# Pair distances and neighbour sums in one block, with the first rows fetched early and the row blocks taken from the middle

## The chip, the cores and the metric

The kernel runs on one core of one Trainium2 chip. Its time is the device time of one execution in microseconds (us). Smaller is better.

## What is computed

Four graph layers are applied to 3125 nodes with 64 features each, over 103,125 edges. The change touches only the attention of the first (hyperbolic) layer. For every edge (row, col) it needs a distance between two node vectors, a softmax over the edges of a row, and a weighted sum of the neighbours' vectors:

```python
e = -2.0 / sqrt_c0 * jnp.arctanh(jnp.clip(sqrt_c0 * rn, 1e-08, CLIP))
e_max = jax.ops.segment_max(e, row, num_segments=N)
ex = jnp.exp(e - e_max[row])
denom = jax.ops.segment_sum(ex, row, num_segments=N)
attention = ex / (denom[row] + 1e-16)
...
att_log_h = jax.ops.segment_sum(weighted, row, num_segments=N)
```

The kernel does this densely. It forms the distance of every pair of nodes (3200 x 3200 after padding) and multiplies by a matrix `counts` that says how many edges join a pair.

## The kernel before

Everything is tiled in blocks of 128 nodes: `NBK` is 25 blocks, `NP` is 3200 columns, `HALF` is 12. Two functions follow one another, each with a block of its own (a block is a piece of program for all engines; it ends with a barrier of the five engines).

`pair_distances` (line 768) walks over n = 0 to 24. TensorE makes the products of row block n with all columns (`products`, L868). VectorE clips the 13 column blocks that the row block owns (n to n+12, cyclic; `clip`, L968) into `pd_m`, ScalarE takes two square roots (`root_above` L930, `root_of` L934), VectorE joins them into `pd_out` (`join`, L974). The sync engine's queue (SP) stores this half of the row block to the DRAM array `near` (`store`, L832). The other half follows from symmetry: TensorE transposes the 12 blocks (`turn`, L884), ScalarE copies them to `pd_across` (`evacuate`, L922), and SP stores them as a column of `near` (`store_turned`, L839). `load` (L825) brings `halves` in bfloat16, from which VectorE makes a penalty and a running minimum (`lower`, L994). So a row block r of `near` is complete once r itself is stored and the twelve blocks ahead of it (cyclic) are stored turned. For r = 12 these are blocks 0 to 11. For r = 0 the last of them is block 24.

After the loop the minimum is turned into a row `toprow`: transposes and reductions (L904, L1027), two square roots and a logarithm on ScalarE (L947, L949, L951), and a broadcast by seven matrix products with seven copies (L913, L954).

`near_sums` (line 1051) walks over n = 0 to 24 again. SP fetches row block n of `near` into one of four slots of `ns_ring` (L1069) and row block n of `counts` into one of three slots of `ns_cnt` (L1072), 1.6384 MB each. ScalarE takes the logarithm (L1079), VectorE subtracts `toprow` (`less_top`, L1102), ScalarE takes the exponential (L1084), VectorE multiplies by the counts (`weigh`, L1108), each in two parts of 1536 and 1664 columns. TensorE adds `val`(n) times the row into an accumulator of seven banks that was filled with zeros before (L1046, L1126). On both engines the work of n stands interleaved with the second half of the work of n-1. The slot of `ns_ring` comes free when TensorE has summed row n-4 (`summed`), the slot of `ns_cnt` when VectorE has weighed row n-3 (`weighed`). SP issues in the order near(n), counts(n), near(n+1), and each waits at its place in that order.

Of the kernel before, what the change touches and what calls it, by code (L numbers as in the profile page):

```python
# [766 lines left out]

def pair_distances(nc, d, k):

    with ExitStack() as ctx:  # L770
# [3 lines left out]
        across = sb("pd_across", [P, 2, HALF, P])  # L774
# [12 lines left out]
        tp = dn[:, 2:4, :]  # L787
        flat = dn[:, :, :].rearrange("p a b -> p (a b)")
        not_diag = sem("pd_not_diag")
        loaded, turned_stored = ([sem(f"pd_{x}{s}") for s in range(2)] for x in ("loaded", "turned_stored"))  # L790
# [28 lines left out]
        with nc.Block() as block:  # L819
            @block.sync  # L820
            def _(sp):
# [19 lines left out]

                load(0)
                load(1)
                for n in range(NBK):
                    if n + 2 < NBK:
                        load(n + 2)
                    if n >= 1:
                        store(n - 1)
                    if n >= 2:
                        store_turned(n - 2)  # L850
                store(NBK - 1)
                store_turned(NBK - 2)
                store_turned(NBK - 1)
                for s in range(3):
                    sp.wait_ge(stored[s], 16 * sum(stores_of(n) for n in range(s, NBK, 3)))
                for s in range(2):
                    sp.wait_ge(turned_stored[s], 16 * sum(turned_stores_of(n) for n in range(s, NBK, 2)))

            @block.tensor
            def _(pe):  # L860
# [48 lines left out]
                for g, (a, w) in enumerate(SPANS):  # L909
                    pe.wait_ge(diag, g + 1)  # L910
                    if g >= 2:
                        pe.wait_ge(row_out, g - 1)
                    nc.tensor.matmul(dn[:, g % 2, 0:w], k["ones"][:, :], dg[:, g % 2, 0:w],  # L913
                                     start=True, stop=True).then_inc(row, 1)

            @block.scalar
            def _(act):
# [31 lines left out]
                nc.scalar.sqrt(topc[:, 0, :], topc[:, 0, :]).then_inc(top_rooted, 1)  # L949
                act.wait_ge(top_near, 2)  # L950
                nc.scalar.activation(topc[:, 0, :], topc[:, 1, :], ACT.Ln).then_inc(top_rooted, 1)  # L951
                for g, (a, w) in enumerate(SPANS):
                    act.wait_ge(row, g + 1)
                    nc.scalar.copy(k["toprow"][:, a:a + w], dn[:, g % 2, 0:w]).then_inc(row_out, 1)  # L954

# [86 lines left out]

def zero_sums(nc, k, acc, rows):

    for i, (a, w) in enumerate(SPANS):
        last = nc.tensor.matmul(acc[0:rows, i, 0:w], k["zeros"][:, 0:rows], k["zeros"][:, 0:w],  # L1046
                                start=True, stop=False, skip_group_check=True)
    return last


def near_sums(nc, d, k):

    with ExitStack() as ctx:
        sb, ps, sem = tools(nc, ctx)
        ring = sb("ns_ring", [P, 4, NP])
        cnt = sb("ns_cnt", [P, 3, NP])
        acc = ps("ns_acc", [P, 7, BANK])
# [1704 lines left out]
```

## Time and profile before

| | |
|---|---|
| median of 3 runs | 2687.83 us (2672.22 to 2688.77: 2688.77, 2672.22, 2687.83) |
| the profiled execution, its own time | 2685.07 us |
| its span | 2683.2 us |
| busiest engines over the span | VectorE 73%, TensorE 66%, ScalarE 61% |
| stretch of `pair_distances` | about 567 to 828.4 us |
| stretch of `near_sums` | 828.6 to 1041.2 us |

The shares over the whole span are averages over some fifteen stages with different limits; the two stages above are 18% of the span. In the rows below, times are us from the start of the span. A timeline row gives start, duration, engine, line, operation, output and input, and in brackets how long the engine stood idle before it and what it waited for.

### The profile page before, as it was taken

How to read it: one execution, taken by the hardware profiler on the slowest of the kernel's cores; microseconds unless marked ns; L12 is line 12 of the kernel's file. 1: busy time of each engine (PE TensorE's matmuls, PEld its weight loads, DVE VectorE, ACT ScalarE, POOL GpSimd, SP SyncE). 2: the span in 40 equal slices, each digit the busy share in tenths (PEclk: the TensorE clock that was granted, in tenths of full speed). 3: DMA queues.
4: the chain of work that ended last, by engine and by line, in shares of the span. 5: the costliest groups of instructions: out<-in, count | busy, mean ns of one | idle time of the engine just before them, and what ended most of it. 6: DMA issues, size and time to landing. Idle time of an engine off the chain costs nothing. (4 is left out here: it accounts for less than half of the span.)

```text
span 2683.2 us, 36349 instructions
## 1 busy us (share of the span) xinstructions
PE 1781.9 (66%) x7343; PEld 1051.2 (39%) x7357; DVE 1957.4 (73%) x3446; ACT 1639.3 (61%) x2264; POOL 917.6 (34%) x936
## 2 busy tenths in 40 slices
PE   2465666469996774796667777766676667751845
PEld 1143434334442221332444444434444434431845
DVE  4598988479996997586277777777777777757244
ACT  0067777525455774684488888888788888840010
POOL 1010000000000000131377777777777777743000
PEclk8688888669998997798686776678777886655978
DMA  3035444328878992593266676667676676642625
GB/s 96 25 128 177 171 165 175 112 74 272 267 253 319 427 426 104 189 307 117 69 204 210 197 215 198 205 198 207 192 212 200 200 211 194 206 139 82 248 100 219
DMA packets 349438, 517.33 MB, mean 193 GB/s; under 512 B 42355, under 2 KB 280771, under 8 KB 342923
## 3 DMA queue, kind: packets, MB, share of 16 engines
q1 hardware_dynamic: 315434, 421.04, 45.3%
q0 software_dynamic: 26752, 54.71, 8.8%
q10 hardware_dynamic: 7200, 40.96, 4.0%
q8 instruction: 24, 0.39, 0.1%
q14 instruction: 28, 0.22, 0.0%
HBM read 282.64 MB, written 236.39 MB: 193 GB/s over the span
## 5 line engine op out<-in xcount | busy, mean ns | idle before, releaser
L1883 POOL DMA_INDIRECT es_got<-w,es_idx x808 | 801.7, 992 | 342.6 <-issue 318.5
L1483 PE MATMUL acc<-src_hot,dst_hot 128*128 128x401 f16 x1008 | 229.2, 394 | 128.5 <-DVE src_hot L1455 89.3
L1975 PE MATMUL es_w2p<-ident,es_got 128*128 128x128 f32 x404 | 104.8, 406 | 291.4 <-DMA es_got<-w,es_idx 291.1
L1645 POOL COPY ss_val<-val 128x65 f32 (+1 forms) x25 | 40.8, 1636 | 691.0 <-POOLq L1574 600.8
L1455 DVE TENSOR_SCALAR src_hot<-iota,col_key 128x400 f16<-128x400 f16 x1008 | 248.0, 319 | 0.0
L1483 PEld LDWEIGHTS acc<-src_hot,dst_hot 128*128 128x128 f16 x1008 | 148.9, 150 | 208.7 <-issue 188.1
L1975 PEld LDWEIGHTS es_w2p<-ident,es_got 128*128 128x128 f32 x404 | 69.5, 216 | 373.3 <-issue 357.2
L2152 ACT COPY es_rows<-es_rp 128x512 f32<-128x512 f32 x202 | 118.4, 586 | 158.5 <-PE es_rp L2001 157.3
L2001 PEld LDWEIGHTS es_rp<-ident,es_s 128*128 128x128 f32 x808 | 153.3, 205 | 119.8 <-ACT es_rows L2152 103.7
L2001 PE MATMUL es_rp<-ident,es_s 128*128 128x128 f32 x808 | 193.9, 387 | 7.4 <-DVE es_s L2109 4.4
L2014 PE MATMUL en_pb<-en_d,blk 128*128 128x512 f32 x202 | 182.3, 1002 | 4.6 <-ACT en_d L2119 4.2
L1126 PE MATMUL ns_acc<-ns_ring,val 128*65 128x512 f32 (+1 forms) x350 | 146.4, 560 | 57.3 <-DVE ns_ring L1108 57.3
L2081 DVE TENSOR_TENSOR es_lg<-es_dn,es_w2p 128x512 f32<-128x512 f32 x101 | 69.4, 687 | 139.1 <-ACT es_dn L2134 80.1
L868 PE MATMUL pd_dn<-hT 66*128 66x512 f32 (+1 forms) x350 | 151.8, 588 | 9.0 <-DVE pd_self_least L1006 4.9
L1512 ACT COPY cbuf<-acc 128x401 f32<-128x401 f32 x200 | 98.4, 492 | 92.0 <-issue 52.6
L1551 POOL COPY deg_part<-cbuf 128x4 f32 x50 | 32.9, 659 | 333.2 <-ACT cbuf L1512 333.2
L1140 PE MATMUL ss_acc<-ss_w,ss_val 128*65 128x512 f32 (+1 forms) x350 | 134.4, 546 | 0.0
L2138 ACT ACT_TABLE_LOAD x102 | 130.9, 1283 | 1.8
L2134 ACT ACT_TABLE_LOAD x101 | 129.6, 1283 | 1.8
L2104 DVE TENSOR_TENSOR_SCAN es_s<-es_dec,es_s,es_e 128x512 f32<-128x512 f32 x101 | 129.6, 1283 | 0.0
L2065 DVE SCALAR_TENSOR_TENSOR es_dn<-en_pb,pc,en_rs 128x512 f32<-128x512 f32 x101 | 75.8, 751 | 73.7 <-ACT en_rs L2130 73.7
L2089 DVE TENSOR_TENSOR_SCAN es_mx<-es_lg,es_mx,es_pen 128x512 f32<-128x512 f32 x101 | 128.6, 1273 | 0.0
(505 smaller groups left out, 4153.3 us busy)
## 6 DMA issues: line engine op xcount, KB each, us to landing
rows<-es_rows SPq DMA_DIRECT2D x202, 256.0 KB, 2.8
counts_part<-cbuf SPq DMA_DIRECT2D x50, 800.0 KB, 3.7
ns_ring<-near SPq DMA_DIRECT2D x25, 1600.0 KB, 11.4
ns_cnt<-counts_part SPq DMA_DIRECT2D x25, 1600.0 KB, 10.6
n_ct<-turned ACTq DMA_DIRECT2D x50, 800.0 KB, 6.1
lg_plane<-es_lg SPq DMA_DIRECT2D x101, 256.0 KB
top_plane<-es_mx SPq DMA_DIRECT2D x101, 256.0 KB
ss_cnt<-counts_part SPq DMA_DIRECT2D x25, 832.0 KB, 4.6
```

Of the source, the lines that this page charges most:

```text
L868: nc.tensor.matmul(dn[:, i, 0:w], k["hT"][0:W66, 1, n * P:(n + 1) * P], k["hT"][0:W66, 0, a:a + w], start=True, stop=True).then_inc(prods, 1)
L1126: last = nc.tensor.matmul(acc[0:W65, i, 0:w], k["val"][:, n, 0:W65], ring[:, n % 4, a:a + w], start=False, stop=False, skip_group_check=True)
L1140: last = nc.tensor.matmul(acc[0:W65, i, 0:w], val[:, s, :], w_[:, s, a:a + w], start=False, stop=False, skip_group_check=True)
L1455: TS(src_hot[:, s, i, 0:PART].unsqueeze(1), k["iota16"][:, 0:PART].unsqueeze(1), k["col_key"][:, bass.ds(BATCH * b + i, 1)], None, ALU.is_ ...
L1483: last = nc.tensor.matmul(flat[:, bass.ds(places[i], PART + 1)], dst_hot[:, s, :, i], src_hot[:, s, i, 0:PART + 1], start=False, stop=Fals ...
L1883: pool.indirect_dma_start(got[:, s, t, half * 2 * F:(half + 1) * 2 * F], None, d["w23"], bass.IndirectOffsetOnAxis(ap=idx[:, s, half, t:t ...
L1975: last = nc.tensor.transpose(w2p[:, t * P:(t + 1) * P], got[:, s, t, 0:4 * F:2], k["ident"][:, :])
L2001: last = nc.tensor.transpose(to[:, i, :, :], x[:, s, t * P:(t + 1) * P], k["ident"][:, :])
L2014: nc.tensor.matmul(pb[:, s, :], blk2[:, :], d1[:, :], start=True, stop=True).then_inc(lin_b, 1)
L2104: nc.vector.tensor_tensor_scan(s0[:, s, :], dec[:, s, :], e[:, s, :], s0[:, o, BANK - 1:BANK], ALU.mult, ALU.add).then_inc(s0_ready, 1)
L2134: nc.scalar.activation(dn[:, s, :], dn[:, s, :], ACT.Gelu, scale=pc[:, 2:3], bias=pc[:, 3:4])\
L2138: nc.scalar.preload_act_table_set("natural_log_exp_and_others")
```

## The change

Both functions become one block. The block of `near_sums` ends, with its barrier and the buffer `ns_cnt`. `ns_ring` is now allocated in `pair_distances`. The counts lie in three buffers that the distances no longer use: `pd_m`, `pd_out` and `pd_across` (widened from 3072 to 3200 columns). The accumulator is `pd_dn`. The sums take the row blocks in the order 12, 13, ..., 24, 0, ..., 11 (`FIRST_WHOLE`). The first three of them, blocks 12, 13 and 14, are fetched in halves during the distances, at n = 16 to 21. The hand-written load of ScalarE's table for logarithm and exponential stands ahead of the logarithm of the minimum.

```diff
+FIRST_WHOLE = [(HALF + i) % NBK for i in range(NBK)]
...
+        turned_rows = sb("pd_across", [P, NP])
+        across = turned_rows[:, 0:2 * HALF * P].rearrange("p (s h e) -> p s h e", s=2, e=P)
+        ring = sb("ns_ring", [P, 4, NP])
+        cnt = (m[:, :, :].rearrange("p a b -> p (a b)"), out[:, :, :].rearrange("p a b -> p (a b)"), turned_rows)
+        ahead = {16 + 2 * i + c: (i, c) for i in range(3) for c in range(2)}
...
+                def fetch_half(n, i, c):
+                    assert FIRST_WHOLE[i] <= n - 2
+                    for s in range(3):
+                        sp.wait_ge(stored[s], 16 * sum(stores_of(j) for j in range(s, n - 1, 3)))
+                    for s in range(2):
+                        sp.wait_ge(turned_stored[s], 16 * sum(turned_stores_of(j) for j in range(s, n - 2, 2)))
+                    sp.dma_start(ring[:, i, columns(c)], d["near"][row(i), columns(c)]).then_inc(near_loaded[i], 16)
+
+                def fetch_counts(i):
+                    sp.dma_start(cnt[i % 3][:, 0:NP], d["counts"][row(i), :]).then_inc(cnt_loaded[i % 3], 16)
...
                     if n + 2 < NBK:
                         load(n + 2)
+                    if n in ahead:
+                        fetch_half(n, *ahead[n])
                     if n >= 1:
                         store(n - 1)
                     if n >= 2:
                         store_turned(n - 2)
                 store(NBK - 1)
+                fetch_counts(0)
                 store_turned(NBK - 2)
                 store_turned(NBK - 1)
                 for s in range(3):
                     sp.wait_ge(stored[s], 16 * sum(stores_of(n) for n in range(s, NBK, 3)))
+                fetch_counts(1)
                 for s in range(2):
                     sp.wait_ge(turned_stored[s], 16 * sum(turned_stores_of(n) for n in range(s, NBK, 2)))
+                fetch_counts(2)
+                for n in range(3, NBK):
+                    if n >= 4:
+                        sp.wait_ge(summed, n - 3)
+                    sp.dma_start(ring[:, n % 4, :], d["near"][row(n), :]).then_inc(near_loaded[n % 4], 16)
+                    sp.wait_ge(weighed, 2 * (n - 2))
+                    fetch_counts(n)
...
+                pe.wait_ge(row_out, len(FOURS))
+                zero_sums(nc, k, dn, W65)
+                for n in range(NBK):
...
+                            last = nc.tensor.matmul(dn[0:W65, i, 0:w], k["val"][:, FIRST_WHOLE[n], 0:W65], ring[:, n % 4, a:a + w],
+                                                    start=False, stop=False, skip_group_check=True)
...
+                nc.scalar.preload_act_table_set("natural_log_exp_and_others")
                 act.wait_ge(top_near, 2)
                 nc.scalar.activation(topc[:, 0, :], topc[:, 1, :], ACT.Ln).then_inc(top_rooted, 1)
...
+                    if n == 0:
+                        dve.wait_ge(row_out, PARTS[c][1])
...
-            near_sums(nc, d, k)
```

SP's queue in the distance loop, before, where step n = 16 begins. `pd_half<-halves_part` is `load`, `near<-pd_out` is `store`, `near<-pd_across` is `store_turned`:

```order
L839 DMA near<-pd_across 128x11x128
L825 DMA pd_half<-halves_part 128x3200 [waits pd_penned]
L832 DMA near<-pd_out 128x384 [waits pd_fixed]
L832 DMA near<-pd_out 128x1280
L839 DMA near<-pd_across 128x2x128 [waits pd_evacuated]
```

The same place of the changed kernel:

```order
L850 DMA near<-pd_across 128x11x128
L836 DMA pd_half<-halves_part 128x3200 [waits pd_penned]
L863 DMA ns_ring<-near 128x1536 [waits pd_turned_stored0,pd_stored2,pd_turned_stored1,pd_stored1,pd_stored0]
L843 DMA near<-pd_out 128x384 [waits pd_fixed]
L843 DMA near<-pd_out 128x1280
L850 DMA near<-pd_across 128x2x128 [waits pd_evacuated]
```

One fetch of half a row block stands between the load and the stores, and it waits for the landing of stores that SP issued one step earlier. Five more such fetches stand at n = 17 to 21.

SP's queue where the distances end and the sums begin, before:

```order
L839 DMA near<-pd_across 128x12x128 [waits pd_evacuated]
L819 UNCONDITIONAL_BRANCH [waits pd_turned_stored0,pd_stored2,pd_turned_stored1,pd_stored1,pd_stored0]
L1063 UNCONDITIONAL_BRANCH [waits barrier_Pool_Activation_PE_DVE_SP_release]
L1069 DMA ns_ring<-near 128x3200
L1072 DMA ns_cnt<-counts_part 128x3200
L1069 DMA ns_ring<-near 128x3200
L1072 DMA ns_cnt<-counts_part 128x3200
L1069 DMA ns_ring<-near 128x3200
L1072 DMA ns_cnt<-counts_part 128x3200
L1069 DMA ns_ring<-near 128x3200
L1072 DMA ns_cnt<-counts_part 128x3200 [waits ns_weighed]
L1069 DMA ns_ring<-near 128x3200 [waits ns_summed]
```

The same place of the changed kernel, from the store of row block 24 on:

```order
L843 DMA near<-pd_out 128x128
L866 DMA pd_m<-counts_part 128x3200
L850 DMA near<-pd_across 128x11x128 [waits pd_evacuated]
L850 DMA near<-pd_across 128x128
L850 DMA near<-pd_across 128x12x128 [waits pd_evacuated]
L866 DMA pd_out<-counts_part 128x3200 [waits pd_stored2,pd_stored1,pd_stored0]
L866 DMA pd_across<-counts_part 128x3200 [waits pd_turned_stored1,pd_turned_stored0]
L892 DMA ns_ring<-near 128x3200
L866 DMA pd_m<-counts_part 128x3200 [waits ns_weighed]
L892 DMA ns_ring<-near 128x3200 [waits ns_summed]
L866 DMA pd_out<-counts_part 128x3200 [waits ns_weighed]
```

The seven transfers that followed the barrier without a wait of their own have moved: three rows of `near` are fetched in the loop (above), the first row of counts behind the last store, two rows of counts and the fourth of `near` behind the waits for the landing of the stores. Whatever follows waits for work of the sums, as before.

ScalarE at the same seam, before:

```order
L951 ACT_TABLE_LOAD
L951 ACTIVATE pd_topc<-pd_topc 128x25 [waits pd_top_near]
L954 COPY toprow<-pd_dn 128x512 [waits pd_row] x6
L954 COPY toprow<-pd_dn 128x128 [waits pd_row]
L819 UNCONDITIONAL_BRANCH
L1074 UNCONDITIONAL_BRANCH [waits barrier_Pool_Activation_PE_DVE_SP_release]
L1086 ACT_TABLE_LOAD
L1079 ACTIVATE ns_ring<-ns_ring 128x1536 [waits ns_near_loaded0]
L1079 ACTIVATE ns_ring<-ns_ring 128x1664 [waits ns_near_loaded0]
```

The same place of the changed kernel:

```order
L999 ACT_TABLE_LOAD
L1001 ACTIVATE pd_topc<-pd_topc 128x25 [waits pd_top_near]
L1004 COPY toprow<-pd_dn 128x512 [waits pd_row] x6
L1004 COPY toprow<-pd_dn 128x128 [waits pd_row]
L1009 ACTIVATE ns_ring<-ns_ring 128x1536 [waits ns_near_loaded0]
L1009 ACTIVATE ns_ring<-ns_ring 128x1664 [waits ns_near_loaded0]
```

The two branches with the barrier and the second table load are gone. The first logarithm stands right behind the last copy of `toprow`.

## Rows read from the trace of the kernel before

**Rows 1.** Busy times in one stretch, 22 rows of the sums; columns in its head:

```profile
core 0: us, PE busy (x) PEld busy (x) DVE busy (x) ACT busy (x) POOL busy (x), PEclk, DMA share, GB/s
856.00:1018.00 162.00, 121.52 (x294) 36.83 (x292) 147.16 (x84) 125.60 (x85) 0.00 (x0) 1.00 1.01 426
```

**Rows 2.** Timeline of ScalarE in the middle of the sums, logarithms of two rows:

```profile
928.20 1.48 ACT L1079 ACTIVATE ns_ring<-ns_ring 128x1536 f32<-128x1536 f32 x1 [1.68 <-DMA ns_ring<-near]
...
935.89 1.48 ACT L1079 ACTIVATE ns_ring<-ns_ring 128x1536 f32<-128x1536 f32 x1 [1.68 <-DMA ns_ring<-near]
```

**Rows 3.** Timeline of VectorE over the same row of the sums:

```profile
929.72 1.76 DVE L1102 TENSOR_TENSOR ns_ring<-ns_ring,toprow 128x1536 f32<-128x1536 f32 x1 [0.65 <-ACT ns_ring L1079]
931.39 1.75 DVE L1108 SCALAR_TENSOR_TENSOR ns_ring<-ns_ring,ns_cnt 128x1536 f32<-128x1536 f32 x1
933.06 1.89 DVE L1102 TENSOR_TENSOR ns_ring<-ns_ring,toprow 128x1664 f32<-128x1664 f32 x1
934.86 1.89 DVE L1108 SCALAR_TENSOR_TENSOR ns_ring<-ns_ring,ns_cnt 128x1664 f32<-128x1664 f32 x1
```

**Rows 4.** Timeline of SP's issues there, then the landing line of `ns_ring`:

```profile
929.10 0.33 SPq L1072 DMA_DIRECT2D ns_cnt<-counts_part  x1
932.16 0.32 SPq L1069 DMA_DIRECT2D ns_ring<-near  x1
...
DMA to landing us min/median/max: 6.8/11.4/26.7
```

**Rows 5.** Timeline of the seam, all engines, then SP's first two later issues:

```profile
827.58 0.75 ACT L954 COPY toprow<-pd_dn 128x512 f32<-128x512 f32 x2 [0.47 <-PE pd_dn L913]
828.59 0.32 SPq L1069 DMA_DIRECT2D ns_ring<-near  x1
828.80 1.28 ACT L1086 ACT_TABLE_LOAD   x1 [0.47 <-ACTq L819]
835.44 2.96 ACT L1079 ACTIVATE ns_ring<-ns_ring 128x1536 f32<-128x1536 f32 x2 [5.35 <-DMA ns_ring<-near]
836.95 3.56 DVE L1102 TENSOR_TENSOR ns_ring<-ns_ring,toprow 128x1536 f32<-128x1536 f32 x2 [10.13 <-ACT ns_ring L1079]
848.09 10.47 PE L1126 MATMUL ns_acc<-ns_ring,val 128*65 128x512 f32 x20 [13.89 <-DVE ns_ring L1108]
851.66 0.33 SPq L1072 DMA_DIRECT2D ns_cnt<-counts_part  x1
855.81 0.32 SPq L1069 DMA_DIRECT2D ns_ring<-near  x1
```

**Rows 6.** Timeline of ScalarE, the first logarithms of rows 4 and 24:

```profile
866.13 1.48 ACT L1079 ACTIVATE ns_ring<-ns_ring 128x1536 f32<-128x1536 f32 x1 [1.67 <-DMA ns_ring<-near]
...
1020.92 1.48 ACT L1079 ACTIVATE ns_ring<-ns_ring 128x1536 f32<-128x1536 f32 x1 [1.68 <-DMA ns_ring<-near]
```

**Rows 7.** Distance loop: two steps' busy times, then timeline of SP and ScalarE:

```profile
740.00:758.00 18.00, 17.40 (x68) 8.95 (x68) 17.72 (x20) 9.26 (x10) 0.00 (x0) 1.00 0.83 276
...
724.82 0.80 SPq L839 DMA_DIRECT2D near<-pd_across  x2
726.90 0.33 SPq L825 DMA_DIRECT2D pd_half<-halves_part  x1
731.16 0.80 SPq L832 DMA_DIRECT2D near<-pd_out  x2
...
739.02 0.59 ACT L922 COPY pd_across<-pd_tr 128x512 f32<-128x512 f32 x1 [3.58 <-PE pd_tr L884]
```

**Rows 8.** SP's last stores of the distances, and the landing line of L839:

```profile
812.65 5.12 SPq L839 DMA_DIRECT2D near<-pd_across  x3
...
DMA to landing us min/median/max: 3.7/3.8/4.1
```

**Rows 9.** Page part 6, a fetch of half a row block in a later stage:

```profile
ss_cnt<-counts_part SPq DMA_DIRECT2D x25, 832.0 KB, 4.6
```

**Rows 10.** Granted clock in TensorE's idle time at the seam, two stretches:

```profile
838.00:839.00 1.00, 0.00 (x0) 0.00 (x0) 1.00 (x2) 0.40 (x1) 0.00 (x0) 0.85 0.99 422
839.00:840.00 1.00, 0.00 (x0) 0.00 (x0) 1.00 (x1) 0.00 (x0) 0.00 (x0) 0.50 1.02 435
```

More of the change, by code:

```diff
@@ L914, in _ @@
                                      start=True, stop=True).then_inc(row, 1)
+                pe.wait_ge(row_out, len(FOURS))
+                zero_sums(nc, k, dn, W65)
+                for n in range(NBK):
+                    for c, (lo, hi) in enumerate(PARTS):
+                        pe.wait_ge(weighed, 2 * n + c + 1)
+                        for i in range(lo, hi):
+                            a, w = SPANS[i]
+                            last = nc.tensor.matmul(dn[0:W65, i, 0:w], k["val"][:, FIRST_WHOLE[n], 0:W65], ring[:, n % 4, a:a + w],
+                                                    start=False, stop=False, skip_group_check=True)
+                    last.then_inc(summed, 1)
+                nc.tensor.matmul(dn[0:1, 6, BANK - 1:BANK], k["zeros"][:, 0:1], k["zeros"][:, 0:1],
+                                 start=False, stop=True, skip_group_check=True).then_inc(done, 1)
             @block.scalar
@@ L954, in _, with logarithm, exponential @@
                     nc.scalar.copy(k["toprow"][:, a:a + w], dn[:, g % 2, 0:w]).then_inc(row_out, 1)
+                def logarithm(n, c):
+                    here = ring[:, n % 4, columns(c)]
+                    act.wait_ge(near_loaded[n % 4], 16 * (n // 4 + (2 if n % 4 < 3 else 1)))
+                    nc.scalar.activation(here, here, ACT.Ln).then_inc(logged, 1)
+                def exponential(n, c):
+                    here = ring[:, n % 4, columns(c)]
+                    act.wait_ge(zed, 2 * n + c + 1)
+                    nc.scalar.activation(here, here, ACT.Exp, scale=k["cc"][:, 4:5]).then_inc(exped, 1)
+                for n in range(NBK + 1):
+                    for c in range(2):
+                        if n < NBK:
+                            logarithm(n, c)
+                        if n >= 1:
+                            exponential(n - 1, c)
+                act.wait_ge(done, 1)
+                for i, (a, w) in enumerate(SPANS):
+                    nc.scalar.copy(k["sums"][0:W65, a:a + w], dn[0:W65, i, 0:w])
             @block.vector
@@ L1116, in _, with zero_sums @@
                             weigh(n - 1, c)
[L1118 to L1130 removed]
+def zero_sums(nc, k, acc, rows):
+    for i, (a, w) in enumerate(SPANS):
+        last = nc.tensor.matmul(acc[0:rows, i, 0:w], k["zeros"][:, 0:rows], k["zeros"][:, 0:w],
+                                start=True, stop=False, skip_group_check=True)
+    return last
 def add_weighed(nc, pe, h, s, acc, val, w_, weighed, val_ready, summed):
```

71 lines of the change are left out of this document (8 added, 63 removed).

## The prediction

> **What bounds the kernel now.** The stages ahead of the distances and behind the sums are untouched, so I read only these two stages. I began with the busy times by stretch. In 162 us of the sums the 16 DMA engines are busy all the time (share 1.01, 426 GB/s), VectorE for 147 us of them [rows 1]. The timeline of one row says the same: ScalarE stands idle 1.68 us ahead of each first logarithm, and what it waits for is the row of `near`; one row takes 935.89 - 928.20 = 7.69 us [rows 2]. That is two transfers of 1.6384 MB at 3.84 us each. VectorE's four operations start 1.67, 1.67 and 1.80 us apart, and the fourth, as long as the third, would let go after 1.80: 6.94 us a row with nothing to wait for [rows 3]. ScalarE needs 7.69 - 1.68 = 6.0. So in the sums DMA ends last, VectorE is 0.75 us a row behind it.
>
> At the seam nobody works at pace. The copies of `toprow` end at 828.33, SP issues the first fetch at 828.59, ScalarE waits for it until 835.44, and TensorE's first product starts at 848.09 after 13.89 us of idle time [rows 5]. The DMA engines do use this time, though: they carry the first seven transfers. That is the point of the case. What the change is worth isn't the idle time of the seam, but how much earlier the stream of transfers gets through its work.
>
> **The change, part by part.** *The seam.* The barrier goes; the second table load (1.28 us) lay inside the wait for the first row, and costs nothing either way. The first rows of `near` have been there since the distance loop, so the first logarithm starts at 828.35 instead of 835.44. VectorE's first subtraction starts 836.95 - 835.44 = 1.51 us after it [rows 5]: 829.86. The second follows 1.67 us later, at 831.53, and the full loop of four begins 1.80 us after that, at 833.33. In it the weighing of row 0's second part is the fourth, at 833.33 + 1.67 + 1.67 + 1.80 = 838.47, and ends 1.89 later: 840.4 (851.66 before [rows 5]).
>
> *The first counts and the fourth row.* The last turned store is issued by 812.65 + 5.12 = 817.8 and lands about 4.1 us later [rows 8], 822. Counts 0 is issued behind the store at 809.4 to 810.2, needed only at 835. Three transfers follow from 818 to 822, 3 x 3.84 = 11.5 us of work: all landed by about 836. Row 1's counts are wanted at 842 and row 3 at about 845, so all of them are in time.
>
> *The stream behind.* Then the queue is empty, and the DMA engines stand idle: counts 3 waits for the slot that weighing row 0 frees, 840.4. The row of `near` behind it waits for TensorE to have summed row 0, 932.16 - 929.10 = 3.06 us later [rows 4] : 843.5. (In the kernel before this first gap was 855.81 - 851.66 = 4.15 [rows 5], as TensorE had cooled.) Counts 3 starts on an empty queue; the nearest row is the first fetch of before, also on an empty queue, 6.8 us to landing [rows 4, 5]. It lands at 847.2, and row 4 one transfer later, at 851.0. From there the queue never empties: counts 4 is issued at 840.4 + 6.94 = 847.3, row 5 at 850.4.
>
> *The rest of the sums.* VectorE, unhindered, would want row 4's logarithm at 833.33 + 3 x 6.94 - 1.51 = 852.6: 1.6 us of slack. It shrinks by 0.75 a row, so from about row 7 on ScalarE waits for DMA again, and the pace is that of before, 7.69. Row 4 comes 866.13 - 851.0 = 15.1 us earlier. From row 4 to row 24 it was 1020.92 - 866.13 = 154.8 us [rows 6]; the same again puts row 24 at 1005.8. What follows row 24 is the same work. A second way to the same number: seven transfers are no longer in the stream (7 x 3.84 = 26.9 us less), but it starts 840.4 - 828.6 = 11.8 us later: 15.1.
>
> *What it costs in the distance loop.* VectorE is busy 17.72 of 18 us there and sets the pace, 9.0 us a step; DMA's share is 0.83 [rows 7]. A half row is 0.79 or 0.85 MB, 1.85 to 2.0 us at 426 GB/s, or 0.21 to 0.22 of a step. In six steps the demand is thus 1.03 to 1.05 of what there is: a backlog of 0.3 to 0.5 us a step, under 3 us in all. SP too waits: the turned stores of 724.82 land 3.7 to 4.1 us after their issue [rows 8], so by 729.7; the next store is due at 731.16 [rows 7], which leaves 1.5 us. Queued behind this wait are that store, the next turned stores and the next load. Who waits for them? The copy that refills `pd_across` at 739.02 needs the stores of 724.82 landed [rows 7]: 9 us of slack. The buffer of `pd_out` is refilled three steps later, and a load is issued two steps ahead of its penalty, over 9 us as well. A backlog under 3 us hides in that; I take 0. If the cover were gone, each microsecond of it would count up to once a step.
>
> *Order and buffers.* Taking row blocks from 12 on changes neither counts nor sizes, and counts in three other buffers are read by the same instruction: 0.
>
> **A page against the rows.** The Trainium skill, "DMA: Bandwidth & Descriptors", section "Anatomy of one DMA", puts a transfer at about 2.0 us plus bytes at 436 GB/s. By that counts 3 would take 5.8 us, not the 6.8 of [rows 4], and the gain would be 16.1. I stay with the row. Two more bounds: at the median landing of 11.4 us [rows 4] row 4 comes at 843.5 + 11.4 = 854.9 (gain 11.3); half a row block took 4.6 us in a later stage [rows 9], plus 0.8 MB more at 426 GB/s gives 6.5 for a whole (gain 15.4).
>
> The same skill's page "TensorE: Matmul & The Clock Gate", section "Part 1: The HAM clock gate (the "warmup" mystery)", warns that an idle array falls to half its clock. Here TensorE stood idle from 848.09 - 13.89 = 834.2 on [rows 5]; the clock was 0.85 on average at 838 to 839 and 0.50 after [rows 10]. In the changed kernel it has work again at 836.8, when the first part of row 0 is weighed, so I expect the full clock; at half, near(4) is issued 1.1 us later, still behind counts 3 on the queue, and little is lost.
>
> **The sum.** 2685.07 - 15.1 = 2670.0 against the profiled execution. The median of the three runs is 2.8 higher than it, and they lie 16.6 apart, more than the gain. I take 2671. About 1% (27 us) is what a measurement of this kernel can tell from no change.
>
> **The rivals.**
> *Compute sets the pace to the end.* If the head start of three rows carried the sums at VectorE's 6.94, row 24 would be due at 852.6 + 20 x 6.94 = 991.4: 29.5 us earlier, 2656. For it: all rows would have to be there in time. Against it: 426 GB/s at a share of 1.01 [rows 1], where this pace needs 3.28 MB in 6.94 us, 472 GB/s. 0.08.
> *Mostly hidden anyway.* The stream is the bound already; if it is slower to refill (both first transfers at 11.4 us, or a backlog that leaves counts 1 and 2 late), row 4 comes at 858 to 861, and only 5 to 8 us are left: 2679. For it: landings of up to 26.7 us occur [rows 4]. 0.18.
> *Slower: the fetches choke the distance loop.* Demand above 1.0 there, and SP blocked on landings. If each of the six steps laid bare one landing of stores (4.1) and one of its own half row (4.6), it cost 52 us: 2685 - 15 + 52 = 2722. It decides from 15 / 6 = 2.5 us a step. Against it: the 9 us of slack above. 0.06.
> *My forecast*, 12 to 17 us: 0.65. What is left, 0.03, is for things unseen.
>
> **How the numbers follow.** The forecast alone lies at 2668 to 2673 by the sum, and up to 2676 by the median. The scatter of three runs adds some 8 us either way. The range runs from the compute rival (2656) to just over the hidden one (2683); beyond lie the choked loop and half of the scatter of the compute rival. Faster by over 1% (under 2661) needs the compute rival, or the forecast with a low median: 0.15. Slower by over 1% is the choked loop: 0.05. Within 1%: 0.80.
>
> **What would show it.** First logarithm within 0.1 us of the last copy of `toprow`; weighing of row 0 done 12 us behind it; idle DMA engines just ahead of the fetch of counts 3; no wait for `near` in rows 0 to 6, then 0.7 to 1.7 us in each; row 4 to row 24 in some 155 us from its landing; 9.0 us a step in the distance loop, also at n = 16 to 21, with a DMA share near 1.0. The prediction is wrong if that step grows, if ScalarE never waits again, or if it waits already at row 1 or 3.

## The result, and the profile after

The changed kernel takes 2675.61 us in the median of 20 runs (2661.18 to 2682.14), the kernel before 2688.27 in the median of 20 runs on the same chip (2672.22 to 2699.31). The ratio is 0.9948 with a 95% interval of 0.9934 to 0.9961: 10.5 to 17.7 us less, 14.0 in the middle (the two medians themselves lie 12.7 apart). The forecast was 2671 (2656 to 2683) and "within 1%", with 15.1 us of gain in its sum.

The profiled execution took 2681.41 us, span 2679.6. Against the span of before that is only 3.6 us less, so the first thing to do is to find a stretch that the change alone decides. I take the sums from the start of the last copy of `toprow` to the start of the copies that take the finished sums out. Timeline of ScalarE, kernel before, these two ends:

```profile
827.58 0.75 ACT L954 COPY toprow<-pd_dn 128x512 f32<-128x512 f32 x2 [0.47 <-PE pd_dn L913]
...
1038.05 3.17 ACT L1095 COPY hT<-ns_acc 65x512 f32<-65x512 f32 x7 [8.09 <-PE ns_acc L1129]
```

The same two ends in the changed kernel, and between them the first logarithms of rows 4, 5, 6, 7 and 24 (timeline of ScalarE, answers to [rows 6]):

```profile
836.02 0.75 ACT L1004 COPY toprow<-pd_dn 128x512 f32<-128x512 f32 x2 [0.44 <-PE pd_dn L950]
836.66 4.35 ACT L1009 ACTIVATE ns_ring<-ns_ring 128x1536 f32<-128x1536 f32 x3
...
860.94 1.48 ACT L1009 ACTIVATE ns_ring<-ns_ring 128x1536 f32<-128x1536 f32 x1 [3.64 <-DMA ns_ring<-near]
...
868.88 1.48 ACT L1009 ACTIVATE ns_ring<-ns_ring 128x1536 f32<-128x1536 f32 x1 [1.93 <-DMA ns_ring<-near]
...
876.56 1.48 ACT L1009 ACTIVATE ns_ring<-ns_ring 128x1536 f32<-128x1536 f32 x1 [1.68 <-DMA ns_ring<-near]
...
885.78 1.48 ACT L1009 ACTIVATE ns_ring<-ns_ring 128x1536 f32<-128x1536 f32 x1 [3.22 <-DMA ns_ring<-near]
...
1016.40 1.48 ACT L1009 ACTIVATE ns_ring<-ns_ring 128x1536 f32<-128x1536 f32 x1 [1.68 <-DMA ns_ring<-near]
...
1033.54 3.17 ACT L1024 COPY hT<-pd_dn 65x512 f32<-65x512 f32 x7 [8.09 <-PE pd_dn L962]
```

Before: 1038.05 - 827.58 = 210.47 us. After: 1033.54 - 836.02 = 197.52. The sums take 12.95 us less. The first logarithm starts at 836.66, just as the last copy ends (836.77), instead of 7.11 behind its end.

The other spans of the traces are these. A step of the distances is measured here from one penalty of VectorE to the next, and has the number of the penalty that ends it. The two rows are the penalties of n = 2 and n = 3, so that what lies between them is step 3 (timeline of VectorE; first the kernel before, then the changed one):

```profile
598.30 0.99 DVE L985 TENSOR_SCALAR pd_pen<-pd_half 128x3200 bf16<-128x3200 bf16 x1
...
607.25 0.99 DVE L985 TENSOR_SCALAR pd_pen<-pd_half 128x3200 bf16<-128x3200 bf16 x1
```

```profile
601.40 0.99 DVE L1055 TENSOR_SCALAR pd_pen<-pd_half 128x3200 bf16<-128x3200 bf16 x1
...
616.57 0.99 DVE L1055 TENSOR_SCALAR pd_pen<-pd_half 128x3200 bf16<-128x3200 bf16 x1
```

The changed kernel comes to the distances 3.1 us later, and its next step takes 15.17 us instead of 8.95, 6.2 more. The granted clock differs there (busy times by stretch, before and then after; columns as in [rows 1]):

```profile
599.00:607.00 8.00, 7.72 (x31) 4.02 (x31) 7.90 (x8) 3.79 (x5) 0.00 (x0) 1.00 0.57 209
```

```profile
599.00:607.00 8.00, 7.66 (x9) 3.21 (x10) 5.63 (x7) 0.00 (x0) 0.00 (x0) 0.50 0.31 102
```

TensorE ran at 1.2 GHz there, 9 products in 8 us instead of 31. The edit touches nothing ahead of n = 16, and whether that belongs to the change is a question for repeats (below). The account of the span: 3.1 + 6.2, 0.1 in the steps of the distances behind it, 1.0 less between the last penalty and the last copy, 12.95 less in the sums, 0.9 more in the untouched rest. That is -3.6.

The seam, by engine (timeline, answers to [rows 5]; TensorE, ScalarE, VectorE and SP):

```profile
836.83 5.58 PE L1137 MATMUL pd_dn<-zeros 128*65 128x512 f32 x14 [0.62 <-ACT toprow L1004]
838.26 5.23 DVE L1117 TENSOR_TENSOR ns_ring<-ns_ring,toprow 128x1536 f32<-128x1536 f32 x3 [2.97 <-ACT ns_ring L1009]
845.21 8.14 PE L959 MATMUL pd_dn<-ns_ring,val 128*65 128x512 f32 x16 [2.80 <-DVE ns_ring L1123]
846.88 1.88 DVE L1123 SCALAR_TENSOR_TENSOR ns_ring<-ns_ring,pd_m 128x1664 f32<-128x1664 f32 x1
848.79 0.33 SPq L866 DMA_DIRECT2D pd_m<-counts_part  x1
852.52 0.33 SPq L892 DMA_DIRECT2D ns_ring<-near  x1
```

The first product of row 0 starts at 845.21, 8.4 us behind the copies' end at 836.77. The weighing of row 0 ends 12.0 us later, at 848.76, and releases counts 3. TensorE waits 2.80 us instead of 13.89. The stretches around the restart (columns as above):

```profile
844.00:845.00 1.00, 0.00 (x0) 0.00 (x0) 1.00 (x1) 1.00 (x1) 0.00 (x0) 1.00 0.06 26
845.00:846.00 1.00, 0.79 (x2) 0.38 (x3) 1.00 (x2) 1.00 (x2) 0.00 (x0) 0.87 0.03 13
848.00:849.00 1.00, 1.00 (x2) 0.23 (x1) 1.00 (x2) 1.00 (x2) 0.00 (x0) 0.50 0.00 0
849.00:850.00 1.00, 1.00 (x4) 0.35 (x3) 1.00 (x1) 1.00 (x2) 0.00 (x0) 0.93 0.86 141
...
850.00:1018.00 168.00, 127.51 (x310) 38.92 (x309) 153.26 (x89) 128.98 (x87) 0.00 (x0) 1.00 0.99 419
```

Three things are to be seen. The DMA engines stand idle from 844 to 849, as the forecast wanted. The last line answers to [rows 1]: a share of 0.99 for 168 us, so the stream of transfers is again the bound. And the granted clock fell, to 0.50 from 846 to 849, which the forecast did not expect.

SP in the distance loop, changed kernel (waits of SP's queue from 735 to 800, us in total, times, longest; then the issues of the first, second and last of the six half rows, and the one wait of ScalarE that followed):

```profile
SPq L862 <- DMA near<-pd_across: 23.1, 6, 4.7
```

```profile
738.82 0.32 SPq L863 DMA_DIRECT2D ns_ring<-near  x1
...
749.64 0.33 SPq L863 DMA_DIRECT2D ns_ring<-near  x1
...
792.58 0.33 SPq L863 DMA_DIRECT2D ns_ring<-near  x1
```

```profile
802.69 0.59 ACT L971 COPY pd_across<-pd_tr 128x512 f32<-128x512 f32 x1 [4.12 <-DMA near<-pd_across]
```

Six fetches waited 3.9 us each for the landing of turned stores. SP issued them (792.58 - 738.82) / 5 = 10.75 us apart, while a step takes 8.96: SP slipped 1.8 us a step behind the others, 9 us by the last fetch. At 802.69 ScalarE had to wait for a store that SP had issued late. That delay cost 0.1 us here (step 24 took 9.08 instead of 8.96).

### The profile page after: what moved, and what is told of

Same layout as the page of the kernel before. It is cut to its first block and busy times, and to the rows that moved or that the text cites. A ratio compares the mean times of both kernels' runs of the same rounds, so it can differ in the third digit from the quotient of the medians.

```text
span 2679.6 us, 36366 instructions
## 1 busy us (share of the span) xinstructions
PE 1796.9 (67%) x7356; PEld 1048.4 (39%) x7357; DVE 1958.7 (73%) x3446; ACT 1637.9 (61%) x2263; POOL 920.4 (34%) x936
## 5 line engine op out<-in xcount | busy, mean ns | idle before, releaser
L2023 PE MATMUL en_pb<-en_d,blk 128*128 128x512 f32 x202 | 189.0, 1036 | 4.7 <-ACT en_d L2128 4.5
L959 PE MATMUL pd_dn<-ns_ring,val 128*65 128x512 f32 (+1 forms) x350 | 145.8, 559 | 45.2 <-DVE ns_ring L1123 45.2
L1988 PE MATMUL es_w3p<-ident,es_got 128*128 128x128 f32 x404 | 99.5, 391 | 56.8 <-DVE es_s L2118 56.6
```

The source lines that it names most:

```text
L959: last = nc.tensor.matmul(dn[0:W65, i, 0:w], k["val"][:, FIRST_WHOLE[n], 0:W65], ring[:, n % 4, a:a + w], start=False, stop=False, skip_gr ...
L2023: nc.tensor.matmul(pb[:, s, :], blk2[:, :], d1[:, :], start=True, stop=True).then_inc(lin_b, 1)
```

## The experiments

All stretches below are from the last copy of `toprow` to the copies of the sums, in the trace of that kernel. "Step 3" and "step 24" are the distances' steps, as above; "seam clock" is the lowest granted clock in the 20 us behind the last copy; "behind" is the untouched work from the end of the stretch to the end of the span. Ratios are against the kernel before in the same comparison, with their 95% intervals.

| kernel | stretch | seam clock | step 3 | step 24 | behind | time |
|---|---|---|---|---|---|---|
| before | 210.47 | 0.50 | 8.95 | 8.96 | 1645.2 | 2688.27 (20 runs) |
| before, second trace | 210.25 | 0.50 | 15.22 | 8.96 | 1644.3 | 2690.26 (1 run) |
| changed | 197.52 | 0.50 | 15.17 | 9.08 | 1646.1 | 0.9948 (0.9934 to 0.9961) |
| changed, second | 197.34 | 0.50 | 15.26 | 11.85 | 1640.5 | 2671.21 (1 run) |
| changed, third | 196.64 | 1.00 | 15.27 | 10.05 | 1648.2 | 0.9927 (0.9898 to 0.9956) |
| one block only | 204.82 | 0.50 | 15.09 | 8.95 | 1638.9 | 0.9984 (0.9962 to 1.0005) |
| fetch behind the stores | 196.25 | 1.00 | 8.95 | 8.96 | 1641.5 | 2665.96 (1 run) |
| the same, timed | 196.42 | 1.00 | 8.96 | 8.96 | 1645.0 | 0.9959 (0.9940 to 0.9978) |
| three fetches of counts | 180.99 | 0.50 | 15.21 | 9.13 | 1642.3 | 2661.83 (1 run) |
| counts in six buffers | 193.59 | 0.50 | 15.25 | 11.69 | 1637.0 | 0.9928 (0.9903 to 0.9954) |
| six buffers, behind, paced | 192.15 | 1.00 | 8.96 | 8.95 | 1645.5 | 0.9944 (0.9918 to 0.9969) |
| the same, again | 191.90 | 1.00 | 8.96 | 8.95 | 1639.9 | 0.9924 (0.9899 to 0.9948) |
| four rows ahead | 195.95 | 0.50 | 15.21 | 11.37 | 1637.7 | 2680.88 (1 run) |

The first lesson is in the columns of untouched parts: they scatter by 11 us behind the sums and by 6.3 in step 3. The stretch repeats within 0.9 us for the same kernel. Where a few microseconds are at stake, it says what the total can't. It has one disturbance of its own: with the changed kernel, the trace at the full seam clock has a stretch 0.7 to 0.9 us shorter than the two at 0.50. All four traces with the fetches behind the stores have the full seam clock, so that much of their stretch may not be their edit's.

### The two functions in one block, with no row of `near` fetched ahead

```diff
-        ahead = {16 + 2 * i + c: (i, c) for i in range(3) for c in range(2)}
+        ahead = {}
...
-                fetch_counts(1)
                 for s in range(2):
                     sp.wait_ge(turned_stored[s], ...)
-                fetch_counts(2)
+                for i in range(3):
+                    sp.dma_start(ring[:, i, :], d["near"][row(i), :]).then_inc(near_loaded[i], 16)
+                    if i + 1 < 3:
+                        fetch_counts(i + 1)
```

> One block and counts in freed buffers as in the changed kernel, but no row of near is fetched during the distances: rows 0, 1 and 2 follow, with their counts, once the last turned store has landed. Measured from the start of the last copy of toprow to the start of the copies of the sums (before: 827.58 to 1038.05, 210.5 us; changed kernel: 836.02 to 1033.54, 197.5 us). Theory of the stream (what counts is when the stream of transfers gets through its work): the first row is issued at about 822 on the clock of the kernel before, 6.6 us earlier than there, and counts 0 is off the stream, so row 4 comes about 10.8 us earlier and the stretch is 199.5 us; the time falls by about 11 us, a ratio near 0.996, most of the change's gain without any prefetch. Rival (the rows fetched during the distances bring the gain): the stretch stays within 2 us of 210.5 and the ratio above 0.999.

Neither number came: the stretch is 204.82, 5.65 shorter than before, and the ratio 0.9984 where 0.996 was expected; its interval includes 1. Timeline of SP and ScalarE at its seam, then row 4:

```profile
832.92 0.32 SPq L888 DMA_DIRECT2D ns_ring<-near  x1
...
834.74 0.75 ACT L1006 COPY toprow<-pd_dn 128x512 f32<-128x512 f32 x2 [0.35 <-PE pd_dn L952]
...
839.35 2.96 ACT L1011 ACTIVATE ns_ring<-ns_ring 128x1536 f32<-128x1536 f32 x2 [3.85 <-DMA ns_ring<-near]
...
867.24 1.49 ACT L1011 ACTIVATE ns_ring<-ns_ring 128x1536 f32<-128x1536 f32 x1 [0.64 <-DMA ns_ring<-near]
```

The first fetch is issued 1.8 us ahead of the last copy, not 1.0 behind it as before, but the last turned stores landed only some 8 us after their issue (824.85 to 832.92), because counts 0, 1.6384 MB, was queued ahead of them. So of the 12.95 us, 5.65 come with the merged block, which holds the missing barrier, the single table load and the early counts 0 together, and 7.3 from rows fetched ahead.

### The fetches behind the stores of their step

```diff
-                    if n in ahead:
-                        fetch_half(n, *ahead[n])
                     if n >= 1:
                         store(n - 1)
                     if n >= 2:
                         store_turned(n - 2)
+                    if n in ahead:
+                        fetch_half(n, *ahead[n])
```

> The six fetches of half rows stand behind the two stores of their step instead of ahead of them, so that what they wait for has landed long before. Nothing else differs from the changed kernel. There SP waited 23.1 us in six fetches, stores of turned rows landed 7.4 us after issue in the middle, and ScalarE waited 4.1 us once for them. Theory A (SP's wait ahead of its own stores makes the backlog): the fetches wait under 1 us in all, the stores land in 4 to 6 us, ScalarE does not wait, a step stays at 8.95 us. Theory B (the bytes alone, 1.03 to 1.05 of what DMA can carry, make it): landing stays above 7 us and ScalarE still waits for a store once or more. Under both the stretch from the last copy of toprow to the copies of the sums stays at 197.5 us, within 1 us.

The waits of SP's queue from 735 to 830 in this kernel:

```profile
SPq L843 <- DVE pd_out L1048: 28.6, 9, 5.0
...
SPq L863 <- DMA near<-pd_out: 0.8, 1, 0.8
```

The bytes and the rows fetched are the same, and the 23.1 us of waiting for landed stores are 0.8. SP now waits for VectorE, which is to say that it is ahead. ScalarE doesn't wait for a store any more and step 24 is 8.96. Turned stores land after 4.4 us in the median (7.3 in the changed kernel), and from 735 to 790 the DMA engines' share is 1.02 (0.95 in the changed kernel, 0.83 before) with no step grown. What bound SP in the changed kernel was the place of the fetch in its order, not the bandwidth. One expectation failed by a little, the stretch: 196.25 where 197.5 within 1 was expected. The third trace of the changed kernel, with the same seam clock of 1.00, has 196.64.

The same kernel timed:

> The kernel with the six fetches behind the stores of their step (as in e2), timed. Its trace showed the same stretch (196.3 us) and no step of the distances above its usual time. Theory (the last step's 2.7 us are the whole cost of the fetches): 13 to 14 us less than before, ratio 0.995, not to be told from the changed kernel by time, while its trace again shows 8.96 us for step 24. Rival (the good step 24 was chance): step 24 takes above 11 us here.

The second trace agrees with the first (196.42, step 24 8.96), the times with the changed kernel: 2677.77 (11 runs) beside 2673.58 (6 runs) for the changed kernel on the same chip. 0.1 to 2.9 us can't be told from nothing by times; that the wait is gone is shown by the trace alone.

### Counts fetched for three rows only

```diff
-                    sp.wait_ge(weighed, 2 * (n - 2))
-                    fetch_counts(n)
...
-                    dve.wait_ge(cnt_loaded[n % 3], 16 * (n // 3 + 1))
+                    dve.wait_ge(cnt_loaded[n % 3], 16)
```

> Only the first three row blocks of counts are fetched and every later row is weighed with one of them, so this kernel leaves out half of the bytes of the sums' stream and computes other sums. Theory (DMA ends last in the sums): VectorE goes at its own 6.94 us a row to the end, ScalarE's waits for near vanish, and the stretch from the last copy of toprow to the copies of the sums falls from 197.5 to about 181 us. Rival (the pace of 7.69 us comes from the chain between the engines or from the four slots of the ring, not from the bytes): it stays above 195 us.

This kernel leaves out the counts of rows 3 to 24 and weighs those rows with the first three, so its sums are other sums. The stretch is 180.99. Busy times by stretch:

```profile
880.00:1000.00 120.00, 100.25 (x244) 30.59 (x243) 120.00 (x70) 103.99 (x70) 0.00 (x0) 1.00 0.64 232
```

With half the bytes gone, VectorE is busy 120.00 of 120 us and its four operations start 6.94 us a row apart (939.68 to 946.62), the number that the prediction had worked out. DMA's share is 0.64. So the transfers are the bound of the changed kernel, by 16.5 us in this stretch. One expectation failed: ScalarE still waits for `near` in each row (0.90, 0.99, 0.71 us in three rows in a row). It runs ahead of VectorE and then waits, which costs nothing: "ScalarE waits for DMA" is not by itself a sign that DMA sets the pace. VectorE's idle time is.

### Counts in six buffers

```diff
+        half_buf, pen_buf = sb("pd_half", [P, NP]), sb("pd_pen", [P, NP])
+        half, pen = (t[:, :].bitcast(BF16).rearrange("p (s e) -> p s e", s=2) for t in (half_buf, pen_buf))
...
-        cnt = (..., turned_rows)
+        cnt = (..., turned_rows, half_buf, pen_buf, top)
```

Counts 3, 4 and 5 are fetched at the seam, once the buffers' last readers are done; later counts three rows further ahead.

> Counts lie in six freed buffers instead of three (the bfloat16 pairs pd_half and pd_pen and pd_top come on top), and rows 3, 4 and 5 of counts are fetched at the seam too, without a wait for work of the sums. Theory of the stream: the idle time of the DMA engines behind the seam (about 5 us in the changed kernel) is filled and row 4 of near still comes at about the same time, but two transfers fewer stand between it and row 24, so the stretch falls from 197.5 to about 190 us and the ratio to the kernel before is near 0.992. Rival (after the seam the restart of near, gated by the sums of row 0 and the four slots, decides): under 2 us gained over the changed kernel, ratio near 0.995.

The stretch is 193.59: 3.9 us won against the changed kernel, one transfer, where the forecast wanted two. First logarithms of ScalarE that wait, and the stretch around the first:

```profile
866.89 1.48 ACT L1017 ACTIVATE ns_ring<-ns_ring 128x1536 f32<-128x1536 f32 x1 [3.89 <-DMA ns_ring<-near]
...
886.97 1.49 ACT L1017 ACTIVATE ns_ring<-ns_ring 128x1536 f32<-128x1536 f32 x1 [2.29 <-DMA ns_ring<-near]
```

```profile
867.00:874.00 7.00, 5.70 (x15) 1.77 (x14) 6.93 (x5) 7.00 (x5) 0.00 (x0) 1.00 0.68 241
```

The seam's idle time is filled, but with counts for rows 3 to 5 in place only rows of `near` are due behind row 4, each when TensorE has summed one; the queue then runs at 0.68. The hole moved 20 us down the stream instead of closing. The late store cost as much here as in the second trace of the changed kernel (a wait of 5.59 us of ScalarE, step 24 11.69), so the time, 2669.92 in 7 runs, holds both.

### Six buffers, fetches behind the stores, and counts 6 moved forward

```diff
+                    i = n + (n < 10) + (n < 5)
+                    if n >= 4 and n not in (5, 10):
+                        sp.wait_ge(weighed, 2 * (i - 5))
+                        fetch_counts(i)
```

> Three things together: counts in six buffers; the fetches of half rows behind the stores of their step; and counts handed out so that the queue never runs dry behind row 4 (counts 6 behind row 4, none behind rows 5 and 10, otherwise one each). Theory of the stream: from row 4 to row 24 there are 38 transfers instead of 40 in the changed kernel (where they took 155.5 us, 3.89 each), and no idle time of the DMA engines, so the stretch from the last copy of toprow to the copies of the sums is about 190 us (changed kernel 197.5, six buffers without this pacing 193.6), the distances have no step above 9.6 us after step 3, and the ratio to the kernel before is near 0.991. Rival (the four slots of near, each held from issue to the sums, are what bounds the first rows, and one transfer is all that can be won): 193 us or more, ratio near 0.993.

> The kernel with six buffers of counts, paced, and with the fetches behind the stores (as in e5), timed once more beside the changed kernel. By its trace the stretch is 192.2 us and step 24 is 8.95: 18 us less than before, ratio 0.993, and about 6 us less than the changed kernel. If the intervals overlap, the order of the two rests on the traces alone.

The stretch is 192.15 and 191.90, between the forecast's 190 and the rival's bound of 193, and step 24 is 8.95 in both. The ratios are 0.9944, where 0.991 was expected, and 0.9924, where 0.993 was. One stretch of the first trace:

```profile
860.00:867.00 7.00, 5.86 (x16) 1.82 (x15) 7.00 (x5) 5.36 (x5) 0.00 (x0) 1.00 0.85 320
```

The hole is smaller (0.85 instead of 0.68), not gone. That won next to nothing, though. The first logarithms of rows 4 and 24, in the kernel with six buffers and then in the first trace of this one (timeline of ScalarE):

```profile
866.89 1.48 ACT L1017 ACTIVATE ns_ring<-ns_ring 128x1536 f32<-128x1536 f32 x1 [3.89 <-DMA ns_ring<-near]
...
1018.17 1.48 ACT L1017 ACTIVATE ns_ring<-ns_ring 128x1536 f32<-128x1536 f32 x1 [1.69 <-DMA ns_ring<-near]
```

```profile
858.91 1.49 ACT L1018 ACTIVATE ns_ring<-ns_ring 128x1536 f32<-128x1536 f32 x1 [2.49 <-DMA ns_ring<-near]
...
1010.15 1.48 ACT L1018 ACTIVATE ns_ring<-ns_ring 128x1536 f32<-128x1536 f32 x1 [1.68 <-DMA ns_ring<-near]
```

From row 4 to row 24 that is 151.28 us without the pacing and 151.24 with it (150.80 in the second trace). What made the stretch 1.4 to 1.7 us shorter lies ahead of row 4, which came 24.4 us behind the last copy there and 23.0 and 23.2 here. The seam clock was 0.50 there and 1.00 here, so most of the difference may be the clock's, and the rival, that one transfer is all that can be won, stands.

The times are 2673.36 (8 runs) and 2668.56 (6 runs). Both are faster than the kernel before. Against the changed kernel on the same chip (2673.58) the second is 5.0 us lower in the median, about the 4.7 by which its stretch is shorter, but the intervals of the two ratios overlap (0.9899 to 0.9948 and 0.9898 to 0.9956). By the traces it is the best of these kernels that compute the same sums, for its step 24 and for a stretch of which the clock may own a part; by times that is open.

### A fourth row fetched ahead

```diff
-        ahead = {16 + 2 * i + c: (i, c) for i in range(3) for c in range(2)}
+        ahead = {16 + 2 * i + c: (i, c) for i in range(4) for c in range(2)}
```

> A fourth row block is fetched during the distances, in halves at n = 22 and 23, ahead of the stores like the other six; the row no longer follows at the seam. Theory (six steps of fetching eat the 9 us of slack of pd_across, each by about 1.8 us, and only then does a step grow): the last three steps of the distances together take 4 to 9 us longer than 3 x 8.95, ScalarE waits for stores of turned rows at least twice, and the stretch behind toprow gains nothing (197 us, within 1), since the queue then runs dry earlier. Rival (the slip recovers by itself, or more slack is there than reckoned): the last three steps stay within 1 us of 26.9.

Waits of ScalarE from 735 to 835:

```profile
ACT pd_across L972 <- DMA near<-pd_across: 9.7, 2, 5.4
```

Two more fetches ahead of the stores use up what cover was left. Step 24 is 11.37, and from the penalty of n = 24 to the last copy it takes 33.19 us instead of 28.96: against the first trace of the changed kernel (11.37 - 9.08) + 4.2 = 6.5 us more. Against its second and third trace, whose step 24 was longer already, it is 3.7 and 4.4. ScalarE waited for stores twice, as expected. The expectation of 4 to 9 us for the last three steps held only if what follows the last penalty is counted in: steps 22 to 24 alone grew by 2.4 us. The stretch of the sums is 195.95, just outside the 197 within 1 expected. What the fourth row wins in the sums, 0.7 to 1.6 us, it loses twice over or more in the distances.

### Both kernels again

No edit; the question is the step at half the clock, and how far one trace can be trusted.

> The changed kernel once more, word for word, for the scatter of one execution. What differed by 6.2 us between the two traces was step 3 of the distances (8.95 us before, 15.17 changed), in which TensorE ran at half its clock. Theory (chance of the granted clock): step 3 takes 8.95 or 15.2 us whatever the kernel, and need not be 15.2 here. Rival (the new layout slows the start of the distances): it is 15.2 again here and never in the kernel before. The last step, 9.08 us in the first trace and 11.69 in the kernel with six buffers, whose distances are the same, should lie between 8.95 and 12.

> The kernel before once more, word for word, for the same reason. Theory (chance of the granted clock): steps 2 and 3 of the distances take 8.95, 14.2 or 15.2 us each, in any mixture. Under every theory the steps from 17 on take 8.95 us, and the stretch from the last copy of toprow to the copies of the sums is 210.5 us within 1 us.

> The changed kernel, word for word, timed beside the next two. By the trace its stretch behind toprow is 197.4 us (210.4 before) and its last step of the distances costs 0.1 to 2.9 us more than before: 10 to 13 us less in all, ratio 0.9955 within the scatter of about 0.0025.

The kernel before has the slow step too: its second trace takes 15.22 us for step 3. So the 6.2 us need no edit. Whether an edit shifts the odds is open: over 13 traces step 3 was about 15.2 in eight and 8.95 in five, but only the kernel before showed both. The changed kernel took 15.2 in all three, each of the four traces with the fetches behind the stores 8.95. No time here tells the two cases apart: the changed kernel's gain of 14.0 is not below what its stretch and step 24 give. ScalarE's wait for a turned store came in all three traces of the changed kernel (4.1, 5.7 and 5.1 us), and step 24 grew by 0.1, 2.9 and 1.1. Timed again, the changed kernel came out 19.6 us faster than before (ratio 0.9927), where 0.9955 within 0.0025 was expected; the interval of 0.9898 to 0.9956 overlaps that of the first comparison.

The third trace also shows the seam without a fall of the clock (busy times by stretch, then timeline of SP and ScalarE):

```profile
846.00:851.00 5.00, 3.21 (x7) 0.94 (x8) 5.00 (x4) 5.00 (x4) 0.00 (x0) 1.00 0.00 0
```

```profile
850.55 0.33 SPq L866 DMA_DIRECT2D pd_m<-counts_part  x1
853.62 0.33 SPq L892 DMA_DIRECT2D ns_ring<-near  x1
...
861.32 1.48 ACT L1009 ACTIVATE ns_ring<-ns_ring 128x1536 f32<-128x1536 f32 x1 [2.25 <-DMA ns_ring<-near]
```

Here `near`(4) is issued 3.07 us behind counts 3, where 3.06 were predicted, and row 4 starts 10.77 behind counts 3, where 10.6 were. In the two traces with the clock at 0.50 these are 3.73 and 12.15, and 3.73 and 12.22. Row 5, however, follows row 4 here by 8.41 us (869.73), not by 7.69: from 860 to 861 the DMA engines' share had dipped to 0.65.

## Why the prediction was right, and where it was not

**Right: the mechanism.** The gain is not the idle time of the seam (7.2 us at the first logarithm) but how much earlier the stream of transfers gets on. The run with three fetches of counts shows that the stream is the bound; the merged block and the six buffers show that moving transfers forward moves the end.

**Right: the start of the sums.** First logarithm 0.11 us ahead of the last copy's recorded end; weighing of row 0 done 12.0 us later; DMA idle ahead of counts 3; counts 1 and 2 in time. The turned stores landed later than I had it, and behind counts 0, and still in time.

**Mis-sized: the restart on the empty queue.** The sum had row 4 at 22.7 us behind the seam (851.0 - 828.33). It came at 860.94 - 836.77 = 24.17, 1.5 later. The step that missed is "at half, near(4) is issued 1.1 us later, still behind counts 3 on the queue, and little is lost". It was issued 0.6 later than the sum had it (15.75 behind the seam, not 15.2), and it landed 8.4 us from its issue, not 7.5. In the third trace, without the fall, row 4 came at 22.8. So the fall made row 4 1.4 us late, but little more than half of that reached the end: the stretches differ by 0.7 to 0.9. That the fall is the cause is argued from which traces have it, not shown by a run that sets the clock: near(4) was issued 15.8 us behind the last copy in the first, the second and the four-row trace, with the fall, and 15.1 in the third and in both traces with the fetches behind the stores, without it. The expectation of the full clock failed in two of three.

**Mis-sized too: the stream behind row 4.** The forecast took the 154.8 us from row 4 to row 24 over ("the same again"); they came out at 155.5, 155.2 and 156.0. Row 6 to row 7 alone is 9.2 in all three, with the DMA engines' share at 1.00; with four rows fetched ahead it was 7.7. Why that one row is slow is open. And "From there the queue never empties" did not quite hold, by the share of 0.65 ahead of row 5 in the third trace. So 15.1 - 1.5 - 0.7 = 12.9, the 12.95 of the first trace; in the third, with row 4 where it was forecast, 15.1 less 1.2 behind row 4 leaves the 13.8 found.

The Trainium skill, "DMA: Bandwidth & Descriptors", section "Anatomy of one DMA", gave 5.8 us for such a transfer where the sum used 6.8; the section is on transfers that GpSimd issues, and these are issued by SP. The shortest landing of a fetch of counts in the changed kernel was 6.7 us: the row was the better price.

```profile
DMA to landing us min/median/max: 6.7/10.6/12.2
```

The Trainium skill, "TensorE: Matmul & The Clock Gate", section "Part 1: The HAM clock gate (the "warmup" mystery)", warned of the fall that I argued away. Two traces of the changed kernel agree, at 0.50; the third, at 1.00 throughout, does not, behind the same pause of 2.80 us.

**Wrong: the distance loop at nothing.** I worked out the bytes (a backlog under 3 us) and SP's wait apart, and set both against 9 us of slack. What failed is "A backlog under 3 us hides in that; I take 0". The backlog isn't of bytes. SP issues in order: its wait for the landing of one step's stores holds up the next stores, these land later (turned stores 7.3 us in the median against 3.8 before), and the next wait is longer. It added up to 9 us by the last of the six fetches, about the slack. The cost was 0.1 to 2.9 us a trace; the edit that moves the fetch behind the stores takes it away, and two more fetches ahead of the stores add 3.7 to 6.5 to it. The steps n = 16 to 21 themselves did not grow, as predicted (8.95 to 9.16, as in the kernel before); the debt fell due at step 24. The bytes were the part that was reckoned rightly: a share of 0.95 in the loop, near the 1.0 forecast.

**Wrong: where the waits come back.** "No wait for `near` in rows 0 to 6": ScalarE waited from row 4 on, VectorE was first idle at row 5 (870.39, 0.81 us). I had taken VectorE's schedule for ScalarE's wait. ScalarE runs ahead, so it meets the missing row earlier; and row 4 was late by 1.5 us, which used up VectorE's 1.6 us of slack. In the third trace, where row 4 was in time, VectorE was first idle at row 6 (878.93, 0.65 us), one row short of the forecast. The time doesn't hang on it: DMA-bound from row 5 or row 7, row 24 comes with the stream.

**The rivals.** Compute at VectorE's pace to the end (2656) is what the run with three fetches of counts shows, and only that one. "Mostly hidden" (5 to 8 us) is what the block without fetches ahead brings (5.65), not the change. The choked loop is real in kind and small in size: it decided from 2.5 us a step laid bare; SP slipped 1.8 us a step, and the slack hid most of that.

The total: the forecast's sum said 15.1, the stretch gave 12.95 to 13.8, the distances took 0.1 to 2.9 of that, and the timed difference is 14.0 (10.5 to 17.7). Trace by trace, stretch less distances is 12.8, 10.2 and 12.7; that the timed 14.0 lies nearer to 15.1 than these is luck, within its interval. The changed kernel's 2675.61 lies 4.6 above the forecast of 2671 mostly because the profiled execution that the sum started from lay 3.2 below the median of the kernel before. The times can't tell 13 from 15; the stretches can.

## What to carry to other kernels

When transfers bound a stage, cost a reordering by when each transfer can enter the queue, and look for the next moment when the queue runs dry: filling one hole can open another further down, as with six buffers, and closing that one need not win anything, as with the pacing. A fetch that waits for a landing doesn't belong ahead of stores on an in-order queue; add up its slip over the steps before setting it against a slack. And compare two traces between two events that the change owns, after a repeat of the unchanged kernel has shown how much the rest scatters, and look at the granted clock between them before crediting the last microsecond to an edit.

## What the hardware showed that I had not expected

- TensorE's granted clock fell to 0.50 from 846 to 849 although its pause was 2.80 us and it was at work again from 845.21. In the third trace of the same kernel it stayed at 1.00. Over the ten traces that have this pause of 2.80 us at the seam it fell in five and stayed in five.
- At the start of the distances step 3 takes 8.95 or about 15.2 us; in the first pair of traces the granted clock from 599 to 607 was 1.00 and 0.50. The kernel before did both, unedited. That is 6.2 us of scatter in the total from one step.
- A store's landing depends on what is queued ahead of it. Turned stores landed after 3.8 us in the median alone, 7.3 with a half row ahead of them, and about 8 with a whole row of counts ahead.
